# Another gate for the gathers of a graph network's edge groups

### What is the reference?

```python
for l in range(L):                                   # L = 2
    xn = _layernorm(x, ln1_g[l], ln1_b[l])
    ...
    q, k, v = ...                                    # (n, 8, 16) each, from xn and the degrees
    att = einsum('ehd,ehd->eh', q[dst], k[src]) / scale      # one score per edge and head
    att = nan_to_num(clip(att, -50, 50))
    ex = exp(att - segment_max(att, dst)[dst])
    alpha = ex / (segment_sum(ex, dst)[dst] + 1e-16)
    aggr = segment_sum(v[src] * alpha[:, :, None], dst)
    x = x + (aggr @ Wo[l] + bo[l])
    h = gelu(_layernorm(x, ln2_g[l], ln2_b[l]) @ W1[l] + b1[l])
    x = x + (h @ W2[l] + b2[l])
return _layernorm(x_in + x)
```

### Which lines change?

Before, the first gather of a group waited once, for the beginning of an earlier sum: that of the group four back for groups 4 to 7, three back after that. Now it waits for the beginning of the sum of the group four back and for the copy of the queries of the group one back; and ahead of the fifth of the eight gathers it waits for the beginning of the sum of the group two back. The last two groups of a layer have four chunks or fewer, so they have no second wait.

```diff
                 for g in range(NG):
                     u = g % SLOTS
                     if g >= SLOTS:
-                        pool.wait_ge(sum_begun[l], g - SLOTS + 1 if g < 2 * SLOTS else g - SLOTS + 2)
+                        pool.wait_ge(sum_begun[l], g - SLOTS + 1)
+                        pool.wait_ge(q_copied[l], g)
                     elif l == 0 and g == SLOTS - 1:
                         pool.wait_ge(npair_ready, 1)
                     for c in range(chunks_of(g)):
+                        if g >= SLOTS and c == GC // 2:
+                            pool.wait_ge(sum_begun[l], g - 1)
                         pool.indirect_dma_start(kv[:, u, c, :], None, kv_tab[l][:, :],
                                                 bass.IndirectOffsetOnAxis(ap=src_idx[:, c, at(g)], axis=0)).then_inc(kv_in[l][u], 16)
```

### What did one profiled run look like?

The page is one execution under the profiler, slowest core; times in us unless marked ns, Lnnn a source line. Parts: engine busy times, 40 slices in busy tenths (PEclk is TensorE's granted clock), DMA queues, the critical chain, the costliest instruction groups (busy, mean ns, idle before and its releaser), DMA issues.

```text
span 2696.1 us, 44520 instructions
## 1 busy us (share of the span) xinstructions
PE 1622.9 (60%) x11693; PEld 1420.7 (53%) x11694; DVE 1451.6 (54%) x2484; ACT 1102.6 (41%) x1814; POOL 1598.8 (59%) x1584
## 2 busy tenths in 40 slices
PE   7556555556667666666444655555566666666645
PEld 6445455545566565555433555445555556556544
DVE  9754445445565565555554444445455655655644
ACT  3233333334445545544342333333345544545423
POOL 0446456565666666666635555566666666766663
PEclk9676667677877878776766676677777877777766
DMA  2434334343344444444423333334433443444442
GB/s 68 135 110 125 93 117 123 113 135 109 120 134 125 127 136 128 129 136 135 128 75 107 119 100 115 117 118 129 125 119 120 127 133 122 132 130 125 138 131 83
DMA packets 120301, 322.97 MB, mean 120 GB/s; under 512 B 31459, under 2 KB 43684, under 8 KB 120170
## 3 DMA queue, kind: packets, MB, share of 16 engines
q0 software_dynamic: 75072, 205.10, 25.9%
q1 hardware_dynamic: 44292, 115.07, 13.0%
q10 hardware_dynamic: 838, 1.60, 0.2%
HBM read 313.45 MB, written 9.73 MB: 120 GB/s over the span
## 4 chain that ended last, share of the span: by engine, by line
another core or an unknown queue 24%; DVE 22%; issue 18%; PE 15%; ACT 11%; DVEq 7%; ACTq 2%; DMA 0%; POOL 0%; POOLq 0%
PE ps L1345 7%; DVE dots L1092 7%; PE ps L1363 5%; DVE prod L1082 4%; ACT prod L708 3%; DVEq L390 3%; DVEq L356 2%; ACT dist L699 2%; ACT hotT L702 2%; DVE hot L998 2%; ACT L666 1%; DVE not_nan L1094 1%; ACTq L356 1%; DVE q_parts L845 1%
## 5 line engine op out<-in xcount | busy, mean ns | idle before, releaser
L563 POOL DMA_INDIRECT kv<-kv_tab,src_idx x1564 | 1594.6, 1020 | 1067.7 <-PE ps L1363 428.7
L1363 PE MATMUL ps<-msg,hot 128*128 128x136 f32 x3896 | 733.3, 357 | 378.2 <-DVE acc L993 268.7
L1345 PE MATMUL ps<-q_parts,hotT 128*128 x5844 | 569.7, 266 | 573.6 <-ACT hotT L702 319.8
L1363 PEld LDWEIGHTS ps<-msg,hot 128*128 128x128 f32 x3896 | 678.3, 259 | 432.4 <-issue 249.0
L1345 PEld LDWEIGHTS ps<-q_parts,hotT 128*128 x5844 | 487.5, 121 | 660.2 <-issue 640.4
L708 ACT ACTIVATE prod<-ps 128x1024 f32<-128x1024 f32 (+1 forms) x198 | 200.6, 1013 | 815.3 <-remote 644.1
L1082 DVE TENSOR_TENSOR prod<-kv,prod 128x1024 f32<-128x1024 f32 (+1 forms) x198 | 239.4, 1209 | 454.8 <-ACT prod L708 413.4
L998 DVE SCALAR_TENSOR_TENSOR hot<-dst_col,neg_base,ps 128x1024 f32<-128x1024 f32 (+1 forms) x246 | 311.8, 1268 | 223.7 <-remote 116.6
L1114 DVE TENSOR_TENSOR msg<-kv,ps 128x1024 f32<-128x1024 f32 (+1 forms) x198 | 238.9, 1207 | 101.4 <-issue 63.4
L699 ACT ACTIVATE dist<-dst_rows,neg_node 128x1024 bf16<-128x1024 int32 x246 | 282.0, 1146 | 24.7 <-ACT hotT L702 12.2
L702 ACT ACTIVATE hotT<-dist 128x1024 bf16 x246 | 259.9, 1057 | 43.5 <-ACT dist L699 36.1
(11 more groups left out here) (216 smaller groups left out, 978.2 us busy)
## 6 DMA issues: line engine op xcount, KB each, us to landing
dst_rows<-in_dst SPq DMA_DIRECT2D x194, 512.0 KB
kv<-kv_tab,src_idx POOLq DMA_INDIRECT x1564
kv_tab<-qkv SPq DMA_DIRECT2D x25, 128.0 KB
kv_tab<-qkv SPq DMA_DIRECT2D x3, 768.0 KB
out_tab<-z SPq DMA_DIRECT2D x24, 64.0 KB
out<-out_tab SPq DMA_DIRECT2D x1, 1498.5 KB
hot<-in_L_gnn_W SPq DMA_DIRECT2D x2, 256.0 KB
w<-in_L_gnn_W SPq DMA_DIRECT2D x2, 256.0 KB
```

The source lines that it names most:

```text
L563: pool.indirect_dma_start(kv[:, u, c, :], None, kv_tab[l][:, :], bass.IndirectOffsetOnAxis(ap=src_idx[:, c, at(g)], axis=0)).then_inc(kv_i ...
L1345: last = MM(qd[:, c * P:(c + 1) * P], hotT[:, bass.ds(pr % 2, 1), c * P:(c + 1) * P], q_parts[:, at(t), k * D:(k + 1) * D], start=first an ...
L1363: last = MM(agg, hot[:, u % 2, c, :], msg[:, u % 2, c, :], start=(c == 0), stop=(c == nch - 1))
```

### How fast was the old version?

| what | value |
|---|---|
| time, median of 3 runs | 2681.51 us (2678.25 to 2684.47) |
| profiled execution, its own time | 2698.25 us |
| its span in the profile | 2696.1 us |
| PE busy | 1622.9 us (60%) |
| DVE busy | 1451.6 us (54%) |
| ACT busy | 1102.6 us (41%) |
| POOL busy | 1598.8 us (59%) |
| the gathers, L563 on POOL | 1,564 of 1020 ns, 1594.6 us |
| mean rate of the DMA engines | 120 GB/s |

### What happened to the run time?

The edit cost 9.1% of the run time.

The changed kernel takes 2930.62 us (median, 2923.57 to 2950.1) beside 2687.43 us for the kernel before: ratio 1.0911, 95% interval 1.0877 to 1.0945. It is 243 us slower.

A forecast was written before the change was run, and what follows sets the result against it. GpSimd's gathers were taken to bound the kernel from below, long standstills from above. Saving 132 us on 110 waits and losing 106 us on 88 other groups, about 26 us less, gave 2,655 us, range 2,570 to 2,775.

The forecast's parts named there:

- The step that failed: At GpSimd's gate: it moves from a sum to an earlier copy, opening at 530.5 instead of 536.9 us, 6.4 us sooner.
- the saving of 1.2 us on each of 110 waits (132 us): At GpSimd's 110 waits for a TensorE sum, 428.7 us in all: 1.2 us saved on each, 132 us.
- the copy that was priced: ScalarE's copy of the queries at 529.47 us, taken as the new gate's event, ending at 530.5 us.
- The strongest other side: Lead gone, every standstill stops the gathers 3 to 4 us: 525 us against 429, about 2,775 us; chance of slower 0.42.
- The lost lead: In the other 88 groups, about one group of lead gone, late copies stop GpSimd: 1.2 us lost each, 106 us.

### Why was the prediction wrong?

It forecast 2,655 us (2,570 to 2,775), faster at even odds; the kernel took 2930.62 us beside 2687.43 us.

- **The cause.** GpSimd was made to wait for ScalarE's copy of the queries of the group one back, and ScalarE does not reach that copy while gathers are in flight. In a timeline from 800 to 1,400 us of the changed kernel ScalarE stands still for over 2 us, released by nothing that the profile names, 35 times, and 30 of these end at the end of a run of gathers or within 3 us of it; in the kernel before it is 32 of 33 between 780 and 1,280 us. Gathers wait for a copy, the copy for the gathers to drain. With the copy gate alone the kernel is 1.1007 of the time before; with a wait for the sum of the group two back in its place, 1.0053; with the copy of the group two back as the gate, 1.0957. So it is the event, not the lead and not the added waits: the second wait alone is 1.0029.
- **Where it costs.** In the groups with a feed-forward network in between a group went from 12.42 to 14.95 us in layer one and from 12.53 to 14.84 us in layer two, 218 of the 230 us of span. There GpSimd stops for some 6 us per second group (in one such place 1.4 us from the last gather until ScalarE goes on, 2.8 us to the copy, 1.0 us of copy, 0.75 us to the gather) where it stopped for 1.6 us. Elsewhere a group takes what it took (13.57 and 13.68 us). TensorE's busy time rose by 23 us (1622.9 to 1645.6), a tenth of the loss.
- **The step that failed** said that the gate moves "from a sum to a copy that comes earlier in a group": for the group whose gathers start at 536.92 us it let the new gate open with the copy at 529.47 us. That is the copy of the group two back. The changed gate waits for the group one back, and in the trace of the kernel before that copy starts at 548.53 us, behind all the gathers that it would have to let go:

```profile
545.68 0.95 POOL L563 DMA_INDIRECT kv<-kv_tab,src_idx  x1 [0.30 <-issue]
...
548.53 1.02 ACT L708 ACTIVATE prod<-ps 128x1024 f32<-128x1024 f32 x1 [8.05 <-PE ps L1345]
```

  So it is in all 190 groups that the gate acts on: in the kernel before, the copy of the group one back ends after the group's first gather has started, by 12.8 us in the median (5.3 to 28.4 us). By that trace the gate moved to a later event everywhere, and the saving of 1.2 us on each of 110 waits (132 us) is not there; GpSimd's waits at its gates rose by 329 us (428.7 to 757.9), its whole idle time ahead of gathers by 275 us. Even the copy that was priced does not come earlier where the feed-forward network runs: there it ends after the group's first gather has started in 87 of 96 groups, by 0.75 us in the median. The stretch that was read has no feed-forward network, and its price was put on all 198 groups.
- **What it saw rightly** is that the engines stand until the gathers in flight have drained, and that about one group of lead is lost. It did not draw the consequence: a gate on an engine that stands for the gathers closes a ring. A sum of TensorE can also come only after the drain (with the gate on a sum, at a GELU, it began 2.18 us after the end of the last gather), but it comes soon after, and the end of the copy 3.81 us after ScalarE goes on, behind the GELU and a table load. In the groups with a GELU GpSimd stopped for 7.7 us with the copy gate alone and for 3.3 us with the sum gate, in the groups between for 2.7 and 2.5 us (means).
- **The strongest other side** named this sign: every standstill stops the gathers. It was sized at 525 us of waits and 2,775 us. The waits were 758 us. A stop of 3 to 4 us was right where no GELU lies between the standstill and the copy (3.3 us in a timeline of the kernel with the copy gate one group earlier, 3.4 us in one of the kernel with the copy put ahead of the GELU), and 6 us where one does. With the copy ahead of the GELU the ratio was 1.0311: two thirds of the loss came back.
- **The lost lead** was the prediction's reason for a loss, and VectorE did wait 218.9 us for gathers to land, which it had not before. But with the copy gate one group earlier no such wait is left in the profile, and the time hardly fell (ratio 1.0957 beside 1.1007 for the copy gate alone, with intervals that overlap).
- **The table load** is not what ScalarE stands for. With the GELU and its loads left out the two gates are still 161 us apart (2887.74 and 2726.36 us), and ScalarE stands 8.91 us with no table to load. The Trainium skill, "ScalarE: Activation LUTs", section "What ACT_TABLE_LOAD costs", says that the load takes one of the backing copies that the engine already holds, and gives about 1283 ns for it; the trace agrees (1283 ns each).

Still open is what ScalarE stands for. The profile calls the releaser remote. Halving the gathers all but removed the standstills, and where ScalarE goes on at 1311.33 us the last gather's packets end within 0.1 us; this shows that the standstills hang on the gathers in flight, and not how. The Trainium skill, "Runtime: NRT & Kernel Launch", section "Instruction fetch mechanics", says that an engine fetches its instructions through a DMA queue of its own and that a taken branch can make it wait for such a fetch. The trace does not bear this out as far as its records go: it has 101 packets of the kind "instruction" in the whole span of the changed kernel, and 29 of the 35 standstills counted above hold none of them.

### What carries over to other kernels?

Before a producer's gate is tied to an event, ask whether the engine that makes the event can move while the producer's work is in flight. If it can't, producer and consumer take turns, and here a group more of lead did not help (1.0957). Take the event that comes soonest once the engines go on. Count which group's event the semaphore's value stands for, and read the place of that event in every stage of the kernel, not in one.

### What was not expected of the hardware?

- ScalarE's standstill is tied to no instruction: it sat at the GELU (7.28 us), went over to the copy when that was put first (7.02 us), and stayed without a table load (8.91 us). Each time it ended 1.4 to 1.7 us after the last gather. GpSimd stands with it: in the kernel before its gather at 1211.44 us came 0.34 us after ScalarE went on, though the sum that its gate waits for had begun at 1206.38 us.
- Four gathers in a row left it all but gone: unnamed waits at the copy of 100.2 us instead of 766.3 us. Half the gathers took the kernel with the copy gate alone from 1.1007 of the time before to 0.770 (2064.38 beside 2680.21 us, one run), though GpSimd still waited 786.1 us for the copy.
- Taking out 96 table loads and the GELU in the slots of the kernel before changed its time by nothing (0.9949 to 1.0026): with the gate on a sum, this work of ScalarE was free.
